# SyncE issues the store of a result one step sooner, in front of the load of the context

## The chip, the cores and the metric

The kernel runs on one core of a Trainium2 chip. The metric is the device time of one execution in microseconds, the median of several runs. Beside the timed runs there is one execution that the hardware profiler recorded; every duration and wait below is read from that one.

## What is computed

Two transformer layers work on `x` of shape (32, 128, 128), with a context `ctx_1024` of the same shape. Cut to its core:

```
h   = x  + attention16(layernorm(x),  ctx)            # 16 heads of 8, rotary positions, softmax
h   = h  + experts(layernorm(h))                      # product keys: 8 heads, 32x32 pair scores, the best 16,
                                                      # gelu(x_norm @ down.T) * relu(score), times up (1024 experts)
h   = h  + strided_attention16(layernorm(h), ctx)     # head i sees every 1st, 2nd, 4th or 8th context row
out = h  + int8_product(layernorm(h), rhs)            # rows quantised by their own largest value
```

The 32 batch entries are independent: each is one tile of 128 rows by 128 columns.

## The kernel before

One tile passes through four stages, called a, b, c and d after the four lines above, and the kernel works on several tiles at once, each at another point of its way. Every engine has its own instruction list, written as a loop over steps `s`; in a step an engine handles pieces of several tiles. `at(t, piece)` emits the piece for tile `t` if that tile exists and emits nothing otherwise. The engines are held together by semaphores only: each piece waits for what it reads, and for the place that it writes to be free. A steady step is what repeats from tile to tile.

The pieces that matter here:

- **SyncE (SP)** issues all loads of tiles and all stores of results, in its list's order. `load_x(t)` brings tile `t` of `x` into one of 4 places of `a_x` and waits until stage a of tile `t-4` has been added up (`x1_ready`). `load_ctx(t)` brings tile `t` of the context into one of 2 places of `a_ctx`, in four DMAs, and waits until TensorE has turned the rows of tile `t-2` (`a_tr`, set by the transpose of line 358). `store(t)` (line 280) sends `d_out` of tile `t` to the output and waits for `d_out_ready`.
- **VectorE (DVE)** makes the result of tile `t` by `result` (line 1355). `d_out` has two places (`NOUT` is 2), so the result of tile `t` waits until the store of tile `t-2` has landed. In VectorE's loop `result` is written for tile `s-7`, and VectorE executes strictly in its list's order.
- **TensorE (PE)**: `rows_c` (line 486), which turns the normalised rows for stage c, writes to the same PSUM bank `PT` that the product of stage d stood in, so it waits for `d_out_ready` of tile `t-3`. Behind it in TensorE's list come `project_a` (line 366), the queries of stage c, and all that follows.
- **ScalarE (ACT)** copies what line 486 wrote out of PSUM (`c_xt`).

```
def result(t):                                                # VectorE, line 1355
    dve.wait_ge(S["d_int"], t + 1)
    wait(dve, stored[t % NOUT], 16 * (t // NOUT))
    dve.scalar_tensor_tensor(d_out[:, t % NOUT, :], product_d_at, d_s[:, t % 2, 1:2], x3[:, t % NX3, :],
...
def rows_c(t, by=None):                                       # TensorE, line 486
    pe.wait_ge(S["c_xn_ready"], t + 1)
    freed(pe, by, ("d_out_ready", 1, 1, t - 3), ("x1_ready", 1, 1, t + 2), ("a_ht_ready", 1, 1, t + 2),
```

TensorE's loop numbers run ahead of VectorE's: `rows_a(s-2)`, which ends in the transpose of line 358, stands in TensorE's step `s` and is executed close to VectorE's `result` of its step `s-1`.

Of the kernel before, what the change touches and what calls it, by code (L numbers as in the profile page):

```python
# [71 lines left out]
def wait(eng, sem, value):  # L72
    if value > 0:
        eng.wait_ge(sem, value)


def build(nc, x, ctxt, wq0, wk0, wv0, wo0, norm_w, subq, keys, down, up,
# [3 lines left out]
    def at(t, piece, *which):  # L81

        if 0 <= t < TILES:
            piece(t, *which)
# [12 lines left out]
    def sofar(t):  # L97

        return min(max(t + 1, 0), TILES)
# [14 lines left out]
    with ExitStack() as stack:  # L114
# [136 lines left out]
        @block.sync  # L251
        def _(sp):
            rest = [(raw[:, DOWN:DOWN + EC, :], down.rearrange("(c r) d -> r c d", r=P))]
            rest += [(raw[:, WQ1 + i, :], w) for i, w in enumerate((wq1, wk1, wv1, wo1))]
            rest += [
                (raw[:, RHS, :], rhs),
                (cols[:, 0:1], norm_w.rearrange("(p a) -> p a", a=1)),
                (cols[:, 1:2], bq1.rearrange("(p a) -> p a", a=1)),
                (cols[:, 2:3], bk1.rearrange("(p a) -> p a", a=1)),
                (cols[:, 3:4], bv1.rearrange("(p a) -> p a", a=1)),  # L260
                (bo_rep[:, :], bo1.rearrange("(a n) -> a n", a=1).to_broadcast([P, P])),
                (up_sb[:, :, :], up.rearrange("(c r) d -> r c d", r=P)),
            ]
            assert len(rest) * 16 == REST_LOADED

            def load_x(t):
                wait(sp, S["x1_ready"], sofar(t - NX))
                sp.dma_start(a_x[:, t % NX, :], x[t, :, :]).then_inc(x_in[t % NX], 16)

            def load_ctx(t):  # L270
                wait(sp, S["a_tr"], sofar(t - NCTX))
                for to, first, stride in ((0, 0, 8), (16, 4, 8), (32, 2, 4), (64, 1, 2)):
                    n = P // stride
                    sp.dma_start(a_ctx[to:to + n, t % NCTX, :],  # L274
                                 ctxt[t, :, :].rearrange("(n s) d -> s n d", s=stride)[first])\
                        .then_inc(ctx_in[t % NCTX], 16)

            def store(t):
                sp.wait_ge(S["d_out_ready"], t + 1)
                sp.dma_start(out[t, :, :], d_out[:, t % NOUT, :]).then_inc(stored[t % NOUT], 16)  # L280

            sp.dma_start(const[:, 0:C_COS], table[:, 0:C_COS]).then_inc(S["first_loaded"], 16)
            at(0, load_x)
            at(0, load_ctx)
            sp.dma_start(const[:, C_COS:C_ALL], table[:, C_COS:C_ALL]).then_inc(S["table_loaded"], 16)
            at(1, load_x)
            at(1, load_ctx)
            for to, of in rest:
                sp.dma_start(to, of).then_inc(S["rest_loaded"], 16)
            for s in range(STEPS):  # L290
                at(s + 2, load_x)
                at(s + 2, load_ctx)
                at(s - 8, store)
            for i in range(NOUT):
                sp.wait_ge(stored[i], 16 * len(range(i, TILES, NOUT)))

# [1256 lines left out]
```

## Time and profile before

| what | value |
|---|---|
| median of 3 timed runs | 1111.87 us (1106.1 to 1112.13) |
| profiled execution, own time | 1109.03 us |
| its span, first to last instruction | 1107.2 us |
| mean granted TensorE clock | 0.925 of full speed |
| VectorE busy | 933.8 us, 84% |
| TensorE busy | 931.1 us, 84% |
| ScalarE busy | 730.1 us, 66% |
| GpSimd busy | 705.2 us, 64% |

The span is what the trace covers; 1.83 us of the profiled execution's time lie around it. The profiled execution is 2.84 us shorter than the median of the timed runs. Busy shares are means over a start, some thirty steady steps and a tail, so what bounds a step is to be read from a step.

### The profile page before, as it was taken

To read this page: it belongs to the slowest core of one execution; us is meant where nothing else is said; L and a number is where in the kernel's file an instruction comes from. 1 tells how busy PE (TensorE), PEld (TensorE's weight loads), DVE (VectorE), ACT (ScalarE), POOL (GpSimd) and SP (SyncE) were. 2 spreads that over 40 slices of the span, in tenths; PEclk is the share of its full clock that TensorE was granted. 3 is DMA by queue.
4 is the path that set the end of the run, shared out by engine and by line. 5 is a ranking of instruction groups with operands and counts; after the bars stand their busy time and mean duration, and the time that the engine had idled before them with its cause. 6 is when DMAs were issued, how large, how long until landed. Compare 5 with 4: busy or idle time off the path is not lost.

```text
span 1107.2 us, 24245 instructions
## 1 busy us (share of the span) xinstructions
PE 931.1 (84%) x7424; PEld 763.0 (69%) x7424; DVE 933.8 (84%) x3459; ACT 730.1 (66%) x2274; POOL 705.2 (64%) x471
## 2 busy tenths in 40 slices
PE   7777999989888889888789888889888889899886
PEld 6555777767667667666667767667667668677774
DVE  3788999989888888887889888879888889899982
ACT  3555786767667668667567667667676677678453
POOL 1356776777657667666576667576666676677850
PEclk9989998999989999998899899899899998999895
DMA  5000000000000000000000000000000000000000
GB/s 138 6 6 6 6 6 6 6 9 1 9 9 9 8 9 2 7 9 8 9 8 1 9 8 9 8 9 2 8 9 8 9 7 3 11 4 4 4 3 10
DMA packets 20543, 11.20 MB, mean 10 GB/s; under 512 B 3904, under 2 KB 20160, under 8 KB 20288
## 3 DMA queue, kind: packets, MB, share of 16 engines
q1 hardware_dynamic: 19168, 8.08, 2.7%
q10 hardware_dynamic: 1248, 1.57, 0.4%
q8 instruction: 62, 1.02, 0.4%
q14 instruction: 65, 0.53, 0.2%
HBM read 7.54 MB, written 2.10 MB: 9 GB/s over the span
## 4 chain that ended last, share of the span: by engine, by line
DVE 41%; issue 20%; PE 18%; ACT 8%; POOL 6%; DMA 4%; SPq 3%; DVEq 0%; ACTq 0%; POOLq 0%
DVE b_w L1268 13%; POOL b_sum L979 4%; DVE b_crest L1226 4%; PE H L465 4%; DMA out_dram<-d_out 4%; SPq L274 3%; PE M L366 3%; DVE b_ctop L1232 3%; DVE b_rest L1205 3%; DVE c_nmax L1298 3%; DVE a_nmax L1164 3%; ACT a_p L761 2%; ACT a_kbd L752 2%; DVE b_ctop L1219 2%; PE H L456 2%
## 5 line engine op out<-in xcount | busy, mean ns | idle before, releaser
L979 POOL TENSOR_TENSOR b_sum<-b_sim 128x1024 f32<-128x1024 f32 x224 | 496.8, 2234 | 115.2 <-DVE b_w L1268 115.2
L1268 DVE SCALAR_TENSOR_TENSOR b_w<-b_sum,b_thr 128x1024 f32<-128x1024 f32 x224 | 296.0, 1325 | 0.5 <-issue 0.3
L465 PE MATMUL H<-const,b_w 128*128 128x128 f32 x2048 | 289.7, 291 | 5.9 <-DVE b_w L1268 5.8
L465 PEld LDWEIGHTS H<-const,b_w 128*128 128x128 f32 x2048 | 247.0, 151 | 27.7 <-DVE b_w L1268 12.9
L848 ACT ACTIVATE c_p<-SC,c_nmax 128x128 f32<-128x128 f32 (+3 forms) x512 | 109.7, 331 | 48.5 <-DVE c_nmax L1298 48.4
L1007 POOL TENSOR_TENSOR b_cand<-b_rest,b_top 128x256 f32<-128x256 f32 x32 | 49.4, 1543 | 99.8 <-DVE b_rest L1205 99.8
L761 ACT ACTIVATE a_p<-M,a_nmax 128x128 f32<-128x128 f32 x256 | 74.9, 405 | 42.4 <-DVE a_nmax L1164 42.4
L969 POOL TENSOR_TENSOR a_qkt<-a_rope 128x256 f32<-128x256 f32 x32 | 23.4, 730 | 110.4 <-DVE a_rope L1156 110.4
L1355 DVE SCALAR_TENSOR_TENSOR d_out<-PT,d_s,x 128x128 f32<-128x128 f32 x32 | 11.2, 348 | 90.5 <-DMA out_dram<-d_out 86.7
L730 ACT ACT_TABLE_LOAD x64 | 82.1, 1283 | 1.1
L1268 DVE SCALAR_TENSOR_TENSOR b_w<-b_here,b_thr 128x1024 f32<-128x1024 f32 x32 | 82.3, 2571 | 0.0
L486 PE MATMUL PT<-const,c_xn 128*128 128x128 f32 x32 | 11.7, 365 | 79.2 <-DVE d_out L1355 79.2
L963 POOL TENSOR_TENSOR rstd<-variance,neghalf 128x4 f32<-128x4 f32 (+3 forms) x37 | 34.4, 928 | 67.3 <-DVE variance L1140 64.7
L761 ACT ACTIVATE a_p<-SC,a_nmax 128x128 f32<-128x128 f32 x256 | 69.4, 381 | 6.1 <-DVE a_nmax L1164 6.0
L403 PE MATMUL M<-const,a_p 128*128 128x128 f32 x256 | 42.8, 292 | 32.4 <-ACT a_p L761 32.2
L456 PE MATMUL H<-b_xst,down_t 128*128 128x128 f32 x512 | 67.9, 276 | 0.0
L723 ACT ACTIVATE c_xt<-PT 128x128 f32<-128x128 f32 x32 | 8.9, 277 | 84.9 <-PE PT L486 84.9
L477 PE MATMUL M<-up_sb,b_cg 128*128 128x128 f32 x512 | 63.0, 276 | 0.0
L456 PEld LDWEIGHTS H<-b_xst,down_t 128*128 128x128 f32 x512 | 62.1, 191 | 0.0
L486 PEld LDWEIGHTS PT<-const,c_xn 128*128 128x128 f32 x32 | 5.7, 177 | 80.9 <-issue 80.9
L477 PEld LDWEIGHTS M<-up_sb,b_cg 128*128 128x128 f32 x512 | 59.9, 192 | 0.3 <-DVE b_cg L1275 0.2
L403 PEld LDWEIGHTS M<-const,a_p 128*128 128x128 f32 x256 | 28.3, 145 | 45.8 <-ACT a_p L761 40.2
(169 smaller groups left out, 2368.0 us busy)
## 6 DMA issues: line engine op xcount, KB each, us to landing
a_x<-in_x_dram SPq DMA_DIRECT2D x32, 64.0 KB, 2.0
out_dram<-d_out SPq DMA_DIRECT2D x32, 64.0 KB, 1.8
a_ctx<-in_ctx_dram SPq DMA_DIRECT2D x64, 8.0 KB, 1.6
raw<-in_L_ffn_wq_dram ACTq DMA_DIRECT2D x1, 1024.0 KB, 5.8
a_ctx<-in_ctx_dram SPq DMA_DIRECT2D x32, 32.0 KB, 2.0
a_ctx<-in_ctx_dram SPq DMA_DIRECT2D x32, 16.0 KB, 1.7
raw<-n_L_ffn_expert_down_dram SPq DMA_DIRECT2D x1, 512.0 KB, 5.1
up_sb<-in_L_ffn_expert_up_dram SPq DMA_DIRECT2D x1, 512.0 KB, 5.0
```

The lines of the kernel that those rows point to most:

```text
L403: last = pe.transpose(weights_a_at[g][:, j * P:(j + 1) * P], a_p[:, g, j * P:(j + 1) * P], ident)
L456: last = pe.matmul(H[:, c * P:(c + 1) * P], down_t[:, c, :], b_xst[:, t % 2, :], start=True, stop=True)
L465: last = pe.matmul(H[:, c * P:(c + 1) * P], b_w[:, h % NW, c * P:(c + 1) * P], ident, start=(h == 0 and c % 4 == 0), stop=(h == EH - 1), i ...
L477: last = pe.matmul(ffn_at, b_cg[:, t % 2, c * P:(c + 1) * P], up_sb[:, c, :], start=(c == 0), stop=(c == EC - 1))
L730: act.activation(unused[:, to:to + 1], neghalf[:, 0:1], function)
L761: last = act.activation(a_p[:, g, j * P:(j + 1) * P], scores_a_at[g][:, j * P:(j + 1) * P], ACT.Exp, bias=a_nmax[:, t % 2, h:h + 1])
L848: last = act.activation(c_p[:, g, OFF1[c]:OFF1[c] + NK1[c]], SC[:, sc:sc + NK1[c]], ACT.Exp, bias=c_nmax[:, t % 2, c, g:g + 1])
L963: pool.tensor_tensor(rstd[:, t % 2, lo:hi], variance[:, t % 2, lo:hi], neghalf[:, lo:hi], ALU.pow)\
L979: pool.tensor_tensor(b_sum[:, (len(THERE) * t + k) % NS, :].rearrange("p (i j) -> p i j", j=NKEY), b_sim[:, t % 2, 2 * h, :].unsqueeze(2). ...
L1007: pool.tensor_tensor(b_cand[:, :, NKEY:2 * NKEY], b_rest[:, :, :], top[:, :, 0, 0:1].to_broadcast([P, EH, NKEY]), ALU.add).then_inc(S["b_p ...
L1226: last = dve.match_replace(b_crest[:, h, :], b_ctop[:, h, 0:8], b_cand[:, h, 0:NCAND], LOW)
L1268: dve.scalar_tensor_tensor(b_w[:, h % NW, :], of, b_thr[:, t % 2, h:h + 1], of, ALU.is_ge, ALU.mult)\
```

## The change

In SyncE's loop the line of the store moves up between the two loads, and the tile that it stores in step `s` is `s-7` in place of `s-8`. Nothing else is altered; the rows of the other four engines are the same in number and order.

```
             for s in range(STEPS):
                 at(s + 2, load_x)
+
+                at(s - 8 + 1, store)
                 at(s + 2, load_ctx)
-                at(s - 8, store)
```

The first place is SyncE's list where the first results are stored. `a_x` is the tile of `x`, `a_ctx` the four pieces of a context tile, `d_out` the result; lines 268, 274 and 280 are the load of `x`, the load of the context and the store.

```order
 L274 DMA a_ctx<-in_ctx_dram 64x128
 L268 DMA a_x<-in_x_dram 128x128 [waits x1_ready]
+L280 DMA out_dram<-d_out 128x128 [waits d_out_ready]
 L274 DMA a_ctx<-in_ctx_dram 16x128 [waits a_tr]
 L274 DMA a_ctx<-in_ctx_dram 16x128
 L274 DMA a_ctx<-in_ctx_dram 32x128
 L274 DMA a_ctx<-in_ctx_dram 64x128
+L268 DMA a_x<-in_x_dram 128x128 [waits x1_ready]
 L280 DMA out_dram<-d_out 128x128 [waits d_out_ready]
-L268 DMA a_x<-in_x_dram 128x128 [waits x1_ready]
```

Before, a store stood behind a group of four context loads whose first one waits for `a_tr`; now it stands in front of that group, behind the load of `x`, and a whole further group of context loads lies between it and where the same tile's store stood.

The second place is the end of SyncE's list, where no tile is left to be loaded; the last row waits for all stores.

```order
-L268 DMA a_x<-in_x_dram 128x128 [waits x1_ready]
 L274 DMA a_ctx<-in_ctx_dram 16x128 [waits a_tr]
 L274 DMA a_ctx<-in_ctx_dram 16x128
 L274 DMA a_ctx<-in_ctx_dram 32x128
 L274 DMA a_ctx<-in_ctx_dram 64x128
-L280 DMA out_dram<-d_out 128x128 [waits d_out_ready] x11
+L280 DMA out_dram<-d_out 128x128 [waits d_out_ready] x9
 L114 UNCONDITIONAL_BRANCH [waits stored1,stored0]
```

Before, eleven stores stood behind the last context load; now nine do, and two more went out among the loads.

## Rows read from the trace of the kernel before

**Rows 1.** The page's busy times, instructions and share of the span

```profile
PE 931.1 (84%) x7424; PEld 763.0 (69%) x7424; DVE 933.8 (84%) x3459; ACT 730.1 (66%) x2274; POOL 705.2 (64%) x471
```

**Rows 2.** The page's chain that ended last, shares by line

```profile
DVE b_w L1268 13%; POOL b_sum L979 4%; DVE b_crest L1226 4%; PE H L465 4%; DMA out_dram<-d_out 4%; SPq L274 3%; PE M L366 3%; DVE b_ctop L1232 3%; DVE b_rest L1205 3%; DVE c_nmax L1298 3%; DVE a_nmax L1164 3%; ACT a_p L761 2%; ACT a_kbd L752 2%; DVE b_ctop L1219 2%; PE H L456 2%
```

**Rows 3.** Waits, all engines: us in total, times, longest us

```profile
DVE d_out L1355 <- DMA out_dram<-d_out: 86.7, 22, 4.8
ACT c_xt L723 <- PE PT L486: 84.9, 25, 4.7
...
PE PT L486 <- DVE d_out L1355: 79.2, 23, 4.4
```

**Rows 4.** Waits of SyncE's own queue: us in total, times, longest

```profile
SPq L274 <- PE M L358: 843.6, 29, 31.4
SPq L280 <- DVE d_out L1355: 156.6, 9, 29.5
```

**Rows 5.** Timeline of one steady step: start, us, engine, line, operation [idle before]

```profile
507.37 0.21 DVE L1349 TENSOR_SCALAR d_s<-d_s,rstd 128x1 f32<-128x1 f32 x1
...
507.38 0.27 PE L358 MATMUL M<-const,a_ctx 128*128 128x128 f32 x1
...
507.68 2.73 SPq L274 DMA_DIRECT2D a_ctx<-in_ctx_dram  x4
...
510.46 0.58 SPq L280 DMA_DIRECT2D out_dram<-d_out  x1
511.09 0.43 SPq L268 DMA_DIRECT2D a_x<-in_x_dram  x1
512.33 0.35 DVE L1355 SCALAR_TENSOR_TENSOR d_out<-PT,d_s,x 128x128 f32<-128x128 f32 x1 [4.76 <-DMA out_dram<-d_out]
...
512.83 0.45 PE L486 MATMUL PT<-const,c_xn 128*128 128x128 f32 x1 [4.37 <-DVE d_out L1355]
```

**Rows 6.** Timeline of VectorE, the result two steps earlier

```profile
445.07 0.35 DVE L1355 SCALAR_TENSOR_TENSOR d_out<-PT,d_s,x 128x128 f32<-128x128 f32 x1 [4.01 <-DMA out_dram<-d_out]
```

**Rows 7.** What concerns the tile d_out: the stores, issue to landing

```profile
DMA to landing us min/median/max: 1.5/1.8/2.3
```

**Rows 8.** Windows: us, busy us (instructions) by engine, clock, DMA share, GB/s

```profile
core 0: us, PE busy (x) PEld busy (x) DVE busy (x) ACT busy (x) POOL busy (x), PEclk, DMA share, GB/s
125.02:153.84 28.82, 26.06 (x226) 20.89 (x225) 28.26 (x106) 21.96 (x69) 21.98 (x15) 1.00 0.02 6
153.84:184.96 31.12, 29.04 (x229) 23.42 (x229) 28.43 (x108) 22.75 (x71) 22.04 (x15) 0.89 0.02 6
185.04:213.91 28.87, 26.33 (x230) 21.30 (x229) 28.72 (x109) 22.66 (x72) 22.07 (x15) 1.00 0.02 6
213.91:946.58 732.67, 618.32 (x5004) 511.50 (x5002) 622.97 (x2355) 501.08 (x1565) 489.62 (x310) 0.93 0.03 8
712.59:746.96 34.37, 29.89 (x227) 24.77 (x227) 28.24 (x108) 22.94 (x71) 22.16 (x14) 0.85 0.03 7
975.96:1005.76 29.80, 27.70 (x230) 22.31 (x229) 28.68 (x109) 22.75 (x72) 22.05 (x15) 0.94 0.02 4
1005.76:1034.58 28.82, 26.30 (x231) 21.48 (x229) 28.50 (x106) 22.24 (x71) 21.89 (x15) 1.00 0.01 4
```

**Rows 9.** Waits of VectorE from 153.84 to 184.96 us

```profile
DVE b_cg L1275 <- PE H L465: 2.3, 1, 2.3
```

**Rows 10.** Waits of VectorE from 975.96 to 1005.76 us

```profile
DVE b_cg L1275 <- PE H L465: 1.0, 1, 1.0
```

**Rows 11.** Windows around one stall, columns as in rows 8

```profile
500.00:508.40 8.40, 7.92 (x63) 6.88 (x62) 7.14 (x37) 7.81 (x26) 6.24 (x4) 1.00 0.01 3
508.40:510.20 1.80, 0.06 (x1) 0.00 (x0) 0.00 (x0) 0.25 (x1) 1.80 (x2) 0.99 0.04 8
510.20:517.00 6.80, 4.17 (x20) 4.20 (x21) 4.12 (x22) 1.29 (x4) 1.62 (x2) 0.50 0.09 27
```

**Rows 12.** The page's costliest groups: TensorE's transposes of the expert weights

```profile
L465 PE MATMUL H<-const,b_w 128*128 128x128 f32 x2048 | 289.7, 291 | 5.9 <-DVE b_w L1268 5.8
```

## The prediction

> **What bounds the kernel now.** I read the busy times first: VectorE and TensorE are both busy for 84% of the span [rows 1], so neither is plainly the limit and about 16% of either is waiting that may be removable. Next the chain that ended last: among the compute lines stand a store, `out_dram<-d_out`, and SyncE's line 274, the context load, with 4% and 3% of the span [rows 2]. A store whose landing is on the chain means that somebody waits for a place to come free. The waits say who: VectorE stands 86.7 us at line 1355 in 22 steps, 3.9 us each, until a store has landed; TensorE's line 486 waits 79.2 us for that same line 1355, and ScalarE 84.9 us for line 486 [rows 3]. These are not three costs to be added, but one stall seen by three engines.
>
> Then one steady step in the timeline, in order of time [rows 5]. VectorE is done with line 1349 at 507.58 and has line 1355 next in its list. TensorE's transpose of the context starts at 507.38; it frees a place of `a_ctx`, and at 507.68 SyncE, which had been waiting for just that, issues four context loads in 2.73 us. Only then, at 510.46, does it issue the store. It lands 1.8 us later in the median [rows 7], and at 512.33 line 1355 starts, after 4.76 us of idleness; TensorE's line 486 starts at 512.83, after 4.37. Which store was it? `d_out` has two places, so the result at 512.33 needs the store of the result two steps earlier, at 445.07 [rows 6]. That result lay finished for 65 us: SyncE was not busy, it stood at line 274 for `a_tr`, 843.6 us of the span in 29 waits [rows 4], with the store queued behind.
>
> How long does a step take without the stall? The trace has such steps. The first two results find both places unused, and the last tiles, with no load in front of their stores, are sent out as soon as they are made. Five steps of full work without it take 28.82, 31.12, 28.87, 29.80 and 28.82 us, mean 29.49 [rows 8]. The two long ones have TensorE's clock at 0.89 and 0.94, and VectorE waits 2.3 and 1.0 us in them for TensorE's line 465 [rows 9, 10]. In the other three the clock is 1.00 and VectorE is busy 28.26 to 28.72 of some 28.85 us: then VectorE's list is the bound, and GpSimd with 22 busy and ScalarE with under 23 have room. The 22 steps with the stall, from 213.91 to 946.58, take 732.67 us, 33.30 each.
>
> **The change part by part.** *The store one step sooner.* In the steady step, SyncE has issued four context loads (2.73 us) and the load of `x` (0.43 us) by about 510.9, and the store now stands there. The result that it sends would be the one that VectorE could make at 507.58 in that same step, so it leaves some 3 us after its result in place of 65. It lands about 1.8 us later, and its place is wanted two steps on, about 58 us after the result at 28.85 us a step. The landing has more than 50 us to spare, so the wait of 86.7 us for stores goes to zero whichever landing time of rows 7 is taken. With it go TensorE's wait at 486 and ScalarE's, which only pass it on.
>
> *The store in front of the context load.* The store is one DMA issue of 0.58 us [rows 5]. It can hold the context loads behind it only if its own result is not there yet. But these loads wait for the transpose of the next step, a step after that result. Their issue therefore comes when it does now, directly behind line 358: cost nothing, and the cover is SyncE's 843.6 us of standing. If that cover went, the bill would be one issue a step, 22 times 0.58, or 13 us.
>
> *The load of x.* It keeps its place behind the previous group of context loads and is no longer behind a store, so it is issued 0.63 us sooner (510.46 against 511.09). Nobody waits for it in steady state: nothing gained.
>
> *What is late next.* Line 1355 still needs the product of stage d, line 486 the result. Both are there in the stretches without the stall, where VectorE does not wait at 1355 at all. So a step falls to the steps of rows 8, not further: VectorE's list is full there.
>
> *The tail.* Before, the last 11 stores stood in one row with the first of them overdue, now 9 do; the last store waits for the last result in both, and the end from 946.58 on stays as it is. I count nothing.
>
> *TensorE's clock* is the one term whose size is open. In the stalled step TensorE is busy 0.06 of the 1.80 us from 508.40 on; the granted clock is 0.99 there and 0.50 from 510.20 to 517.00 [rows 11]. That is the lower of its two levels, 1.2 against 2.4 GHz, entered from idleness that the change takes away. But two of the five unstalled steps have such a fall too, so it does not vanish. Bounds: no fall at all gives 28.82 us a step; one like that of the 31.12 us step in every step gives 31.12. I take the mean of the five, 29.49, as they are the nearest rows: the same work, the same engines, no stall.
>
> Sum: 22 times 29.49 is 648.8; 732.67 less that saves 83.9. The span goes from 1107.2 to 1023.3, and the profiled execution from 1109.03 to 1025.1, a factor of 0.9243. Since the median of the runs is 2.84 us above the profiled execution, the same factor on 1111.87 gives **1028 us**. The ends: no fall saves 732.67 less 634.0, or 98.6, and gives 1013; 31.12 in each step saves 48.0 and gives 1064.
>
> **The rivals.** *A fall of the clock in every step.* Once its long idleness is gone TensorE still has thin places, and the two falls in five steps came without any stall. If every step had the larger one, it would take 31.12 us, VectorE would wait 2.3 us a step for line 465, and the time would be 1064. Against it: three of five steps have none.
>
> *The store does not get away sooner, or another wait takes the stall's place.* SyncE works strictly in its list's order; if the load of `x` in front of the store waited long for `x1_ready`, the store would be held as before. It would have to be held over 50 us to matter, and the load of `x` is issued now without a pause behind the store. Or line 1355, freed of the store, would meet the product of stage d some 3.9 us late; VectorE's idleness of at most 0.6 us in the steps with a clock of 1.00 speaks against that. Either would leave the time at 1112.
>
> *Slower: TensorE's clock stays low.* From 1.00 down to 0.85, TensorE's busy time in a step rises from 26.33 to 29.89 us [rows 8], 24 us for a whole unit of clock, and in the unstalled steps some 2.3 us of idleness stand beside it (28.87 less 26.33 is 2.5, 31.12 less 29.04 is 2.1). A step gets as long as the 33.30 of today when busy time reaches 31.0, which is at a clock of 0.81. Below that the change loses: at 0.75 a step takes 26.3 and 6.0 and 2.3, or 34.6, and the kernel some 1141. For it: TensorE has less rest, and more of its slow work then lands on the path of VectorE. Against it: the lowest clock of an unstalled step is 0.89, and the falls in the stalled steps start from idleness.
>
> A rule would have it so. Line 465 is 2048 of the 7424 matmuls, all transposes against the identity [rows 12]. The Trainium skill ("TensorE: Matmul & The Clock Gate", Part 4: PE-mode transpose) says that in transposing the full clock does not engage, as such work does not count as busy in the same way. By that rule the clock would sit near 0.50 whenever transposes prevail, a step would be some 26.3 and 12 and 2.3, or 40.6 us, and the kernel about 1273. The trace does not agree: with the same transposes it grants 1.00 in three unstalled steps.
>
> **How the numbers follow.** A measurement of this kernel can tell about 1% from no change, 11 us. I give 0.82 to the forecast, with falls somewhat rarer or more frequent than in the five steps, 0.10 to a fall in every step, 0.05 to the stall that stays or is replaced, and 0.03 to the clock that stays low. The first two make it faster by over 1%: 0.92. The forecast's own range goes from no fall at all, 1013, to halfway between 29.49 and 31.12, which is 30.3 us a step and 1046. I set 1011 to 1050, with about 2 us below for the spread of runs and a little of the second case above; it leaves out most of that case and the last two, under 2 in 10.
>
> **What would show it.** In the profile after, VectorE's wait at 1355 for the store is gone, and TensorE's at 486 and ScalarE's behind it shrink to a few microseconds. Each store is issued some 3 us after its result. Context loads still follow line 358 at once. Steady steps take 28.8 us where the clock is 1.00, and VectorE is busy over 90% of the span; longer steps have a fall of the clock and a VectorE that waits for 465. I am wrong if steps of full clock stay above 30 us (then another wait has come in), or if the mean granted clock drops below today's 0.93 of the steady stretch [rows 8] (then TensorE is the bound).

## The result, and the profile after

The changed kernel takes 1019.56 us (median of 4 runs, 1017.66 to 1022.34) against 1110.18 us before: a ratio of 0.919, with a 95% interval from 0.9152 to 0.9228. The forecast was 1028, which is a factor of 0.9243.

First, the page of the changed kernel: busy times, and then the chain that ended last by line.

```profile
PE 903.7 (89%) x7424; PEld 730.5 (72%) x7424; DVE 940.4 (92%) x3459; ACT 730.8 (72%) x2274; POOL 704.5 (69%) x471
...
DVE b_w L1269 14%; POOL b_sum L980 11%; DVE b_crest L1227 5%; DVE b_ctop L1233 4%; ACT a_kbd L753 3%; PE H L466 3%; DVE b_rest L1206 3%; DVE c_nmax L1299 3%; DVE a_nmax L1165 3%; DVE b_cg L1276 2%; POOL a_qkt L970 2%; DVE b_ctop L1220 2%; ACT a_p L762 1%; PE PT L415 1%; PE M L404 1%
```

The instructions are the same in number as in [rows 1]. VectorE's busy share rises from 84% to 92%, since its waiting went and its work stayed. Neither a store nor SyncE is among these lines any more, as they were in [rows 2]. (Lines behind SyncE's loop count one higher after the change: 1355 is now 1356, 486 is 487.)

Next the waits of the changed kernel, all engines: us in total, times, longest.

```profile
PE M L404 <- ACT a_p L762: 42.0, 31, 1.5
...
DVE b_cg L1276 <- PE H L466: 12.5, 8, 2.3
...
PE PT L487 <- DVE d_out L1356: 0.8, 1, 0.8
```

Of the three rows of [rows 3], VectorE's wait for a store is gone, TensorE's wait for the result went from 79.2 to 0.8 us, and ScalarE's behind it from 84.9 to 1.7. What VectorE still waits for is TensorE's line 466: 12.5 us in 8 waits over the whole span, of which 7.2 us in 5 waits fall into the 22 steady steps below.

The timeline of one steady step, which answers to [rows 5]:

```profile
536.23 0.20 DVE L1350 TENSOR_SCALAR d_s<-d_s,rstd 128x1 f32<-128x1 f32 x1
536.25 0.27 PE L359 MATMUL M<-const,a_ctx 128*128 128x128 f32 x1
536.36 0.34 DVE L1356 SCALAR_TENSOR_TENSOR d_out<-PT,d_s,x 128x128 f32<-128x128 f32 x1
536.55 1.77 SPq L274 DMA_DIRECT2D a_ctx<-in_ctx_dram  x4
...
537.17 0.31 PE L487 MATMUL PT<-const,c_xn 128*128 128x128 f32 x1
...
538.37 0.58 SPq L268 DMA_DIRECT2D a_x<-in_x_dram  x1
538.99 0.43 SPq L280 DMA_DIRECT2D out_dram<-d_out  x1
```

VectorE goes from line 1350 to the result without a pause, TensorE takes line 487 within a microsecond, and the store that SyncE issues at 538.99 is that of the result of 536.36, 2.6 us after its start. SyncE still stands at line 274 for most of the span:

```profile
SPq L274 <- PE M L359: 756.5, 29, 31.2
SPq L280 <- DVE d_out L1356: 155.8, 8, 30.7
```

Last the windows of the steady steps, from result to result, with the columns of [rows 8]:

```profile
215.75:244.58 28.83, 26.30 (x230) 21.28 (x229) 28.68 (x109) 22.68 (x72) 22.06 (x15) 1.00 0.03 9
244.58:275.69 31.11, 29.02 (x229) 23.43 (x228) 28.66 (x108) 22.78 (x72) 22.05 (x15) 0.89 0.03 8
...
215.75:857.44 641.69, 588.18 (x4997) 475.50 (x4995) 631.02 (x2355) 500.03 (x1563) 485.26 (x309) 0.98 0.03 8
```

The same 22 steps take 641.69 us in place of 732.67, that is 29.17 in place of 33.30 each, and the mean granted clock of the stretch rises from 0.93 to 0.98. Most steps take 28.83 us; five have a fall of the clock and take 29.6 to 31.2. The sum closes: 91.0 us saved in these steps, 1.8 lost before them (the second result comes at 215.75 in place of 213.91), 2.3 lost behind them (162.9 us from 857.44 to the end in place of 160.6 from 946.58); the span goes down by 86.8, from 1107.2 to 1020.4.

### The profile page after: what moved, and what is told of

Same layout as the page of the kernel before. It is cut to its first block, busy times and chain, and to the rows that moved or that the text cites. A ratio compares the mean times of both kernels' runs of the same rounds, so it can differ in the third digit from the quotient of the medians.

```text
span 1020.4 us, 24245 instructions
## 1 busy us (share of the span) xinstructions
PE 903.7 (89%) x7424; PEld 730.5 (72%) x7424; DVE 940.4 (92%) x3459; ACT 730.8 (72%) x2274; POOL 704.5 (69%) x471
## 4 chain that ended last, share of the span: by engine, by line
DVE 43%; issue 30%; POOL 14%; PE 7%; ACT 5%; DVEq 0%; DMA 0%; ACTq 0%; POOLq 0%
DVE b_w L1269 14%; POOL b_sum L980 11%; DVE b_crest L1227 5%; DVE b_ctop L1233 4%; ACT a_kbd L753 3%; PE H L466 3%; DVE b_rest L1206 3%; DVE c_nmax L1299 3%; DVE a_nmax L1165 3%; DVE b_cg L1276 2%; POOL a_qkt L970 2%; DVE b_ctop L1220 2%; ACT a_p L762 1%; PE PT L415 1%; PE M L404 1%
## 5 line engine op out<-in xcount | busy, mean ns | idle before, releaser
L466 PE MATMUL H<-const,b_w 128*128 128x128 f32 x2048 | 280.6, 285 | 6.4 <-DVE b_w L1269 6.3
L466 PEld LDWEIGHTS H<-const,b_w 128*128 128x128 f32 x2048 | 237.1, 147 | 28.4 <-DVE b_w L1269 12.2
L1269 DVE SCALAR_TENSOR_TENSOR b_w<-b_here,b_thr 128x1024 f32<-128x1024 f32 x32 | 90.0, 2814 | 0.0
L995 POOL TENSOR_TENSOR b_cand<-b_top 128x64 f32<-128x64 f32 (+1 forms) x96 | 58.8, 637 | 3.9 <-DVE b_top L1200 3.9
L1227 DVE MATCH_REPLACE8 b_crest<-b_ctop,b_cand 128x94 f32<-128x94 f32 x256 | 58.0, 236 | 0.0
L415 PE MATMUL PT<-a_pt,a_v 128*32 128x128 f32 x1024 | 57.3, 299 | 0.1
L1276 DVE TENSOR_TENSOR b_cg<-H,b_g 128x512 f32<-128x512 f32 x64 | 43.3, 677 | 12.5 <-PE H L466 12.5
L388 PE MATMUL SC<-a_kbd,a_qkt 32*128 32x512 f32 x128 | 36.1, 639 | 20.1 <-ACT a_kbd L753 17.9
```

Source lines behind the costliest of these rows:

```text
L415: last = pe.matmul(heads_a_at[32 * j:32 * j + 32, g * P:(g + 1) * P], a_v[:, t % 2, h, :], a_pt[:, g, j * P:(j + 1) * P], start=True, stop ...
L466: last = pe.matmul(H[:, c * P:(c + 1) * P], b_w[:, h % NW, c * P:(c + 1) * P], ident, start=(h == 0 and c % 4 == 0), stop=(h == EH - 1), i ...
L1227: last = dve.match_replace(b_crest[:, h, :], b_ctop[:, h, 0:8], b_cand[:, h, 0:NCAND], LOW)
L1269: dve.scalar_tensor_tensor(b_w[:, h % NW, :], of, b_thr[:, t % 2, h:h + 1], of, ALU.is_ge, ALU.mult)\
L1276: dve.tensor_tensor(b_cg[:, t % 2, lo:hi], H[:, lo:hi], b_g[:, t % 2, lo:hi], ALU.mult)\
```

## The experiments

**Is it the sooner step or the place in front of the loads?** Four kernels ask what of the change is needed. The first keeps the order of before and stores one tile further on:

```
                 at(s + 2, load_x)
                 at(s + 2, load_ctx)
-                at(s - 8, store)
+                at(s - 7, store)
```

> One half of the change: the store of tile s-7 in step s, but behind the load of the context. Theory: all that counts is that a store lands before its place is wanted, two steps after its result. Here the store leaves behind the next group of context loads, some 28.8 + 2.7 us after its result, and lands about 33 us after it; the place is wanted at 57.7 us. So no wait at line 1355 for a store, steps of 28.8 us at full clock, and 1019 us (1014 to 1025). Rival: the gain needs the store in front of the context loads, since these hold it up in the queue; then a wait stays at 1355 and the time lies between 1060 and 1112.

Measured 1019.55 us, ratio 0.9196 (0.9169 to 0.9223). In the timeline a result, and its store behind the next group of context loads:

```profile
388.24 0.34 DVE L1355 SCALAR_TENSOR_TENSOR d_out<-PT,d_s,x 128x128 f32<-128x128 f32 x1
...
419.26 0.58 SPq L280 DMA_DIRECT2D out_dram<-d_out  x1
```

The store leaves 31.0 us after its result and VectorE waits for none. The second keeps the tile and moves the line:

```
                 at(s + 2, load_x)
+                at(s - 8, store)
                 at(s + 2, load_ctx)
-                at(s - 8, store)
```

> The other half: the store of tile s-8 in step s as before, but in front of the load of the context. Theory: it stands behind the load of x of the same step and leaves some 32 us after its result, again 20 us and more before its place is wanted at 57.7 us: 1019 us (1014 to 1025). Rival: the gain needs the store one step sooner; then the wait of about 3.9 us a step stays and the time is 1100 to 1112.

Measured 1018.16 us, ratio 0.9189 (0.9163 to 0.9215). Here the store leaves 31.6 us after its result (423.74 against 392.09), and again VectorE waits for none. So each half alone brings all of it; together they do no more. The third leaves SyncE's list as it was and gives the result a third place:

```
-NX, NCTX, NXCT, NX1, NX2, NX3, NKV, NOUT = 4, 2, 3, 4, 4, 3, 3, 2
+NX, NCTX, NXCT, NX1, NX2, NX3, NKV, NOUT = 4, 2, 3, 4, 4, 3, 3, 3
...
-        stored = [S["stored0"], S["stored1"]]
+        stored = [S["stored0"], S["stored1"], S["stored2"]]
```

> The old order of SyncE, unchanged, but three places of d_out in place of two. The store still leaves two steps and three us after its result, about 61 us at 28.8 us a step, but its place is now wanted after three steps, 86.5 us. Theory: the wait at 1355 is gone and the time is 1019 us (1014 to 1025), with stores as late as before. Rival: it is the order of SyncE's DMAs that costs (a store among loads), not the place of d_out; then 1100 to 1112 as before.

Measured 1019.61 us, ratio 0.9194 (0.9175 to 0.9213), with stores as late as ever:

```profile
389.69 0.34 DVE L1355 SCALAR_TENSOR_TENSOR d_out<-PT,d_s,x 128x128 f32<-128x128 f32 x1
...
451.77 0.58 SPq L280 DMA_DIRECT2D out_dram<-d_out  x1
```

A store 62 us late costs nothing when its place is wanted 86.5 us after the result. The order of the DMAs as such costs nothing either. The fourth takes the changed order and has one place only (`NOUT` of 1, one semaphore).

> The changed order with only one place of d_out. The stores leave 2.6 to 3.7 us after their results and land 2 us later; the one place is wanted a step later, at 28.8 us. Theory: still no wait for a store at 1355 and 1019 us (1014 to 1025). Rival: the spare time is not what the order of the list says, and a second place is needed; then a wait at 1355 comes back, and 1050 or more.

Measured 1020.98 us, ratio 0.921 (0.9196 to 0.9225), and VectorE waits for no store: each leaves within 4 us of its result. The four together leave one reason: the landing of a store against the moment its place is wanted.

**What did the clock have in it?** The old stall came with a fall of TensorE's clock. Two kernels keep the old order and give TensorE work in the stall. The first repeats matmuls that stand there anyway:

```
-                for i in range(2):
+                for i in (0, 1) * (FILL_C if j else 1):          # FILL_C = 5, in weigh_c
                     g = 2 * j + i
```

> The kernel before, with TensorE kept at work in its stall: the four matmuls pairs of the second half of weigh_c, which stand just in front of line 486, are executed five times with the same operands and the same result (some 4 us of work in a stall of 4.4). Nothing else changes. This prices what the clock alone took of the old step. Theory that the wait for the store is the cost: the wait at 1355 stays near 3.8 us a step, the granted clock no longer falls behind the stall, and a step goes from 33.30 to about 32.7, so 1095 to 1105. Rival, the clock was most of the loss: steps come down to 31 or less and the time to 1065 or less.

Measured 1175.98 us, ratio 1.0612 (1.0573 to 1.0651): neither theory. The windows around one stall (columns as in rows 8):

```profile
502.60:505.70 3.10, 3.10 (x31) 3.10 (x30) 0.04 (x1) 1.11 (x3) 3.10 (x2) 1.00 0.04 11
505.70:512.50 6.80, 6.80 (x34) 6.80 (x34) 4.40 (x24) 1.51 (x5) 1.18 (x2) 0.50 0.09 26
```

In the first window TensorE is recorded as busy all the time, nearly all of it with matmuls of 9 and 27 columns, and the clock falls to its lower level all the same; no one of the 22 steps keeps the full clock. The repeats then outlast the stall: line 487 waits for the result in 3 steps only, and VectorE's waits for line 367 in the 22 steps grow from 8.5 to 19.2 us. These steps explain 23 of the 72 us that the span grew by; the other 49 came at the start and in the tail, where the repeats run too and the store makes nobody wait. The second puts 14 matmuls of 128 columns there:

```
+                for _ in range(FILL_C if j else 0):              # FILL_C = 14, in weigh_c
+                    pe.matmul(B0[:, 256:256 + P], ones[:, :], ones[:, :], start=True, stop=True)
                 for i in range(2):
```

> The kernel before, with TensorE kept at work in its stall by 14 matmuls of 128 columns that nobody reads (an unused part of a PSUM bank), some 3.1 us at full clock in a gap of 4.4, put in front of the second half of weigh_c. The run with narrow repeats (9 and 27 columns) left the clock falling in every step although TensorE was recorded as busy, and ran past the end of the stall at the low clock. Theory that the wait for the store is the cost and the clock a small part: with wide work the clock stays up in most steps, the wait at 1355 stays at 3.8 us, and steps go from 33.30 to about 32.7: 1090 to 1100. Rival, work in the stall costs more than it gives whatever its width: 1112 or more, with a clock that still falls.

Measured 1136.94 us, ratio 1.0232 (1.0193 to 1.0271). The time missed the forecast, for the fill also lengthens the steps that have no stall, and several of those that have one. But it gave what it was run for, steps with the stall and without a fall of the clock. The first row holds all 22 steps, the next two are among the shortest of them; most of the other steps at the full clock wait 4.5 us or more for the store and take 33.4 us and more:

```profile
226.82:964.36 737.54, 673.93 (x5648) 553.55 (x5646) 630.87 (x2355) 500.17 (x1565) 489.55 (x310) 0.98 0.03 8
396.08:428.70 32.62, 29.98 (x257) 24.47 (x256) 28.73 (x107) 22.63 (x71) 22.09 (x14) 1.00 0.03 8
729.73:762.37 32.64, 30.00 (x257) 24.48 (x256) 28.74 (x108) 22.63 (x71) 22.09 (x14) 1.00 0.03 8
```

The kernel before has one such step of its own, with nothing filled in:

```profile
213.91:246.58 32.67, 27.27 (x237) 22.14 (x235) 28.75 (x108) 23.78 (x74) 25.65 (x16) 1.00 0.04 10
```

At the full clock, with VectorE busy the same 28.7 us, a step with the stall takes 32.63 to 32.67 us, and one without 28.83. The wait itself is 3.8 us of a step. Of the 4.13 us that the change saved in each of the 22 steps, some 0.3 are left for the clock: its falls cost about 0.65 of the mean 33.30 before and still cost 0.34 of the mean 29.17 after.

**Where do the falls come from that remain?** In the changed kernel all steady falls begin some 15 us after a result. There TensorE waits 1.43 us for ScalarE's last exponentials (timeline of the changed kernel; the clock is at its lower level from 259.5 to 266.3):

```profile
258.14 0.43 PE L415 MATMUL PT<-a_pt,a_v 128*32 128x128 f32 x8
260.00 1.09 PE L404 MATMUL M<-const,a_p 128*128 128x128 f32 x4 [1.43 <-ACT a_p L762]
```

So the matmuls just in front of that gap are repeated, in the changed kernel:

```
-                for j in range(GROUP):
+                for j in tuple(range(GROUP)) * (FILL_A if g == 1 else 1):    # FILL_A = 4, in weigh
                     h = GROUP * g + j
```

> The changed kernel, with TensorE kept at work in its longest gap, the 1.43 us that it waits for ScalarE's fourth exp group some 14 us behind each result: the group of weigh just in front of it is executed four times in place of once, same operands, same result, some 1.1 us of added work. All falls of the clock in the steady steps come some 15 us behind a result. Theory that the falls come from this gap and cost 0.8 to 2.3 us each: no fall in steady steps, each of them 28.8 us, about 10 us less than the changed kernel: 1006 to 1012. Rival: the falls come of something else, or the added work delays TensorE's list: 1018 or more.

Measured 1007.02 us, ratio 0.9088 (0.907 to 0.9106), the fastest of all kernels here. Its 22 steps:

```profile
213.56:848.05 634.49, 593.13 (x5524) 482.62 (x5523) 631.03 (x2356) 498.15 (x1563) 485.22 (x309) 1.00 0.03 9
```

28.84 us a step, at a clock of 1.00 throughout. So the falls needed that gap, and cost the changed kernel the rest: 641.69 less 634.49 is 7.2 us in these steps, 0.33 each. (Of the 13.3 us between the two spans the other 6 lie at the start and in the tail.) The gap alone does not make a fall: it stands in nearly every step of the changed kernel, 42.0 us in 31 waits, and five of the 22 steps have one. Why these five is not shown.

**What bounds the step of 28.83 us?** VectorE is busy 28.7 of it. If its list is the bound, taking work from it must shorten the step. The pair sums of one expert head were moved to GpSimd, which makes those of the other seven:

```
-HERE = (5,)
+HERE = ()
...
                 at(s - 3, pair_sums, 4)
+                at(s - 3, pair_sums, 5)
                 at(s - 3, pair_sums, 6)
                 at(s - 1, rotated_a)
...
-                at(s - 2, pair_sums_here, 5)
```

> The changed kernel with the pair sums of expert head 5 made by GpSimd like those of the other seven, not by VectorE (line 1251 leaves VectorE's list, one more of line 979 joins GpSimd's). Theory that VectorE's full list now bounds the step: VectorE loses 1.2 us a step, and perhaps another 1.3 if line 1268 for that head then takes what it takes for the others (1.3 us in place of 2.6); GpSimd goes from 22 to 24.3 us of 28.8. Steps of 27.6 or less, 980 to 1000 us. Rival: GpSimd, in its list's order, becomes late for VectorE, or slows it where both work at once: 1019 or more.

Measured 1191.47 us, ratio 1.0739 (1.0709 to 1.0769). The waits say why:

```profile
PE SC L388 <- ACT a_kbd L753: 159.7, 32, 5.8
ACT a_kbd L753 <- POOL a_qkt L970: 148.0, 29, 5.7
```

`rotated_a` (`a_qkt`) now stands behind one more pair sum in GpSimd's list, and ScalarE and TensorE wait for it (8.5 and 17.9 us in the changed kernel); the 22 steps ran at a mean clock of 0.87. With that put right, on top of the filled gap:

```
                 at(s - 3, pair_sums, 5)
-                at(s - 3, pair_sums, 6)
                 at(s - 1, rotated_a)
+                at(s - 3, pair_sums, 6)
```

> The changed kernel with the gap of TensorE filled as in the run of 1007 us, and the pair sums of all heads on GpSimd, but the sum for the rotary positions (line 969 before the change) put in front of the sixth head's pair sums, so that as many pair sums stand ahead of it as in the changed kernel. In the run that moved the sums without this, TensorE waited 159.7 us for ScalarE's keys, which wait for that sum. Theory that only its place in GpSimd's list made that run slow and VectorE's list bounds the step: steps of 27.6 us or less, 965 to 990 us. Rival, GpSimd is too late with one more pair sum at any place: 1007 or more.

Measured 1015.93 us, ratio 0.9149 (0.9102 to 0.9197). VectorE's 22 steps hold 610.47 us of work in place of 631.03, and they still take 639.59:

```profile
212.04:851.63 639.59, 592.63 (x5525) 480.34 (x5524) 610.47 (x2333) 500.50 (x1563) 545.86 (x331) 1.00 0.03 9
```

To keep GpSimd out of it, that work was left out from the third tile on, so that this kernel does not compute the whole result (the other waits that named it were changed to fit, here and in the two kernels above):

```
-                at(s - 2, pair_sums_here, 5)
...
-                    dve.wait_ge(S["b_here_ready"], len(HERE) * t + HERE.index(h) + 1)
+                    dve.wait_ge(S["b_here_ready"], len(HERE) * min(t, 1) + HERE.index(h) + 1)
```

> The run of 1007 us (changed order, TensorE's gap filled) with VectorE's pair sums of the sixth head left out from the third tile on; its expert weights are then made from the sums of the first two tiles, so that part of the result is not computed. VectorE loses 1.2 us of a step, and GpSimd gets no work for it. In the run that moved this sum to GpSimd the step stayed at 28.96 us, with VectorE busy 27.7. Theory that VectorE's list bounds the step of 28.82 us and that the added GpSimd work ate the gain there: steps of 27.6 to 27.9 and 970 to 985 us. Rival, a loop over several engines is as long as VectorE's list: steps of 28.4 to 28.9, 998 to 1008 us.

Measured 1009.51 us, ratio 0.9109 (0.9093 to 0.9125). One of its steps:

```profile
558.96:587.72 28.76, 26.77 (x253) 21.82 (x252) 27.58 (x107) 22.73 (x72) 22.06 (x15) 1.00 0.03 9
```

VectorE has 1.1 us less to do and the step is 0.07 us shorter; 19 of the 22 steps take 28.75 to 28.79. Where the 1.1 us went can be read. The work that is left out stood between VectorE's lines 1150 (`shift`) and 1158 (`a_rope`). The same stretch of VectorE with it, in the kernel with the filled gap, and without it:

```profile
585.65 0.14 DVE L1150 SCALAR_TENSOR_TENSOR shift<-mean_var,rstd 128x3 f32<-128x3 f32 x1
...
589.13 1.23 DVE L1253 TENSOR_TENSOR b_here<-M,b_sim 128x1024 f32<-128x1024 f32 x1
590.27 0.25 DVE L1306 RECIPROCAL c_rec<-B 128x16 f32<-128x16 f32 x1
...
590.76 0.68 DVE L1158 TENSOR_TENSOR a_rope<-M,const 128x512 f32<-128x512 f32 x1
```

```profile
556.02 0.14 DVE L1150 SCALAR_TENSOR_TENSOR shift<-mean_var,rstd 128x3 f32<-128x3 f32 x1
...
559.97 0.26 DVE L1306 RECIPROCAL c_rec<-B 128x16 f32<-128x16 f32 x1 [0.46 <-PE B L555]
...
561.05 0.69 DVE L1158 TENSOR_TENSOR a_rope<-M,const 128x512 f32<-128x512 f32 x1 [0.50 <-PE M L368]
```

With it, VectorE needs 5.11 us from the first line to the last and waits for nothing; without it, it waits 0.46 and 0.50 us for TensorE and needs 5.03. What TensorE hands over there goes back, over ScalarE's normalised rows, to the same `shift`. So over these 5 us a path through ScalarE and TensorE is as long as VectorE's own list to within 0.08 us, and these are the 0.07 us that the step lost. The theory of the full list has fallen for this stretch; for the rest of the step the run says nothing against it, as VectorE waits nowhere else in such a step. The chain that the profile follows back in that kernel runs another way, from VectorE's expert weights over GpSimd's pair sums and `rotated_a` to ScalarE's keys. So the last two put `rotated_a` one pair sum sooner, one with that work left out and one with the whole result:

```
                 at(s - 3, pair_sums, 4)
-                at(s - 3, pair_sums, 6)
                 at(s - 1, rotated_a)
+                at(s - 3, pair_sums, 6)
```

> The run without VectorE's pair sums for the sixth head (again part of the result is not computed), with GpSimd's sum for the rotary positions one pair sum sooner in its list. There the step stayed at 28.76 us with VectorE busy 27.6; the chain went from VectorE's expert weights over two pair sums of GpSimd to the rotary sum, ScalarE's keys, the scores and back to VectorE, and the rotary sum started 0.8 us after its operand was ready. Theory that this loop holds the step: it gets 0.5 to 0.8 us shorter, steps of 27.9 to 28.3 us, 983 to 997 us. Rival: the loop runs elsewhere, and the step stays at 28.7 or more: 1003 or more.

> The run of 1007 us (the whole result computed) with GpSimd's sum for the rotary positions one pair sum sooner, and nothing else. Theory that VectorE's list (28.68 us busy of 28.83) and the loop are equally long here: the step cannot fall below VectorE's list, 28.7 us, so 1003 to 1009 us. Rival: only the loop holds it and VectorE's instructions shrink with it: 28.3 or less, 995 or less.

Measured 1144.4 us, ratio 1.0281 (1.0259 to 1.0304), and 1151.39 us, ratio 1.0345 (1.0318 to 1.0372): both far off on the slow side, against both theories. In the second (timeline, VectorE's expert weights, and one GpSimd sum beside them):

```profile
599.17 2.35 DVE L1270 SCALAR_TENSOR_TENSOR b_w<-b_sum,b_thr 128x1024 f32<-128x1024 f32 x1
...
601.59 3.01 DVE L1270 SCALAR_TENSOR_TENSOR b_w<-b_sum,b_thr 128x1024 f32<-128x1024 f32 x1
601.61 1.91 POOL L981 TENSOR_TENSOR b_sum<-b_sim 128x1024 f32<-128x1024 f32 x1 [1.16 <-DVE b_w L1270]
...
605.85 2.47 DVE L1270 SCALAR_TENSOR_TENSOR b_w<-b_sum,b_thr 128x1024 f32<-128x1024 f32 x1
...
611.70 1.26 DVE L1270 SCALAR_TENSOR_TENSOR b_w<-b_sum,b_thr 128x1024 f32<-128x1024 f32 x1
```

The expert weights take 1.26 us alone and up to 3.01 where a GpSimd sum runs beside them. In this step three are lengthened; the one from VectorE's own pair sums, 3.01 us on the mean in the kernel with the filled gap, takes 1.27 here. The first of the two kernels, with a few steps at the full clock, shows that this is one of two causes:

```profile
367.09:398.13 31.04, 27.22 (x254) 21.80 (x252) 29.65 (x108) 23.23 (x72) 20.98 (x15) 1.00 0.03 8
398.13:432.19 34.06, 30.22 (x253) 23.60 (x252) 29.66 (x107) 23.11 (x72) 20.98 (x15) 0.90 0.03 7
```

At the full clock its step is 2.28 us longer than the 28.76 above, with VectorE busy 2.07 us longer, the lengthened weights. In the second row TensorE's clock falls 14 us behind the result, and the step is another 3.0 us longer; VectorE waits 3.3 us there for line 467, and 0.3 in the first row. The falls are back in nearly every step although the old gap is filled; what sets them off in this order was not tested, and neither was what bounds the step of 28.8 us outside the 5 us above.

## Why the prediction was right

*The wait for the store and its cause.* Right. [rows 3] named the stall, and SyncE standing at line 274 [rows 4] was its cause: four kernels that change only when the store lands or when its place is wanted all end between 1018 and 1021 us.

*The sooner step, and the landing with more than 50 us to spare.* Right; the store leaves 2.6 us after its result, and one place of `d_out` is enough for it. I did not see that either half of the edit would do.

*The store in front of the context loads, at no cost.* Right: line 274 still follows the transpose at once, 536.55 against 536.25 and 0.27, and SyncE stands there for 756.5 us.

*The unstalled steps of the old trace as the measure.* Right in kind: steps of 28.82 and 31.12 us came back to the hundredth as 28.83 and 31.11. The mean was the part off in size. I took 29.49 from five steps of which two had a fall; 22 steps gave 29.17, with falls in five. The difference of 0.32 over 22 steps is 7.0 us. It does not explain the 8.4 us from 1028 to 1019.56 as it stands: the start and the tail, which I counted as unchanged, took back 1.8 and 2.3 us, so the profiled execution came out 2.8 us under the forecast of 1025.1, at 1022.34. The other 5.6 us are spread between runs: the profiled execution was 2.84 us below the median before, and 2.78 above it after. That the profiled execution came out so near is in part luck: 7.0 us too little saved in the steps, and 4.2 us at the ends that I had not counted, worked against each other.

*TensorE's clock.* The bounds held, and the fall of every step as a rival did not come. The stall and its falls did belong together, but the clock had only some 0.3 us of the saving in a step; 3.8 were the wait itself. That the lower level was "entered from idleness" was too narrow: with the stall filled by narrow matmuls, TensorE was busy 3.10 of 3.10 us and the clock still fell to 0.50.

*"VectorE's list is full there", and so the bound.* This sentence said too much. It was read from a busy share of 99.5%, and a step with 1.1 us less on VectorE is only 0.07 us shorter, since a path through ScalarE and TensorE takes 5.03 us where VectorE's list took 5.11. For the rest of the step it is neither shown nor refuted. It did not touch the number, which was taken from steps as they are.

*The rivals.* The slower one asked for a mean clock under 0.81 in the steady steps; it was 0.98. The Trainium skill ("TensorE: Matmul & The Clock Gate", Part 4: PE-mode transpose) says that in transposing the full clock does not engage. By that rule, which the prediction had among its rivals, it would have come below 0.81. The traces disagree, now more clearly than before: 22 steps in a row at 1.00 in the kernel with the filled gap, transposes included.

## What to carry to other kernels

A queue that waits in order holds up what stands behind the wait: when an engine waits for a transfer, look for the age of its data when the transfer was issued, and for what the issuing queue stood at. Here a sooner issue, another place in the list and one more buffer were the same cure, and one was enough. If the trace holds a few steps without the stall, at its start or in its tail, their duration gives a forecast that also shows what remains when the stall is gone; here it was no nearer than the plain sum of VectorE's waits, 86.7 us, which happens to be all but the 86.8 us that the span lost, since 91.0 saved and 4.2 given back elsewhere come to that. And a busy share near 100% does not show that an engine is the bound. Taking work from it tests that, for the place where the work stood: look at what the engine waits for there afterwards.

## What the runs showed of the hardware that I had not expected

TensorE, recorded as busy for 3.10 of 3.10 us with matmuls of 9 and 27 columns nearly all of the time, fell to its lower clock all the same (0.50 from 505.70 to 512.50), and no step of that kernel's 22 kept the full clock. With matmuls of 128 columns in the same stall, 14 of the 22 steps ran at 1.00.

Where one of VectorE's expert weights and one of GpSimd's pair sums start at nearly the same time, one of the two is lengthened. Either the weight takes 3.01 us and the sum its 1.91 (601.59 above), or the weight takes 1.27 and the sum 2.94 (in the first kernel of the experiments, at 386.93 and 387.02). What decides between the two was not tested.
